# Two layers of attention and feed-forward on one core: value products in three chunks, a later copy of the outputs, and another end of the first layer

## What was changed

In the second block, the four value products of a quad (kb = 0 to 3) are issued behind n = 0, 1 and 2 of the even step as 1 + 1 + 2, where they stood as 2 + 2 behind n = 0 and 1. ScalarE's copy of their sums stands one step later, behind the copy of the maxima's rows, and the queue of SyncE is reordered, with the store of the outputs last; the late units with attention move by one quad and the two with values go ahead of them. In the last turn of the first layer's loop, batch 6's statistics stand ahead of the last tile's work, GpSimd's shift of the tile stands behind the last masking, ten matmuls into `pv_bank` are added behind the keys' scores, and the normalization of batch 6 goes to the second block, on GpSimd behind n = 1 of its first step.

```diff
...
                     causal(g - 1, 4)
-                if q is not None:
+                if q is not None and g < QUADS:
                     shift_tile(q)
                     causal(g - 1, 5)
+                if g == QUADS:
+                    shift_tile(q)
                 if u == 3 and ok(y1):
...
                         causal(g, n)
-                if u == 0 and ok(y2):
+                if u == 0 and ok(y2) and g < QUADS:
                     normalize(1, y2)
...
                     magic_tile(q)
+                if g == QUADS:
+                    statistics(1, y2)
                 if u == 3 and ok(a):
...
                     add_tile(q)
-                if u == 0 and ok(y2):
+                if u == 0 and ok(y2) and g < QUADS:
                     statistics(1, y2)
...
                     turn_input(0, a)
+                if g == QUADS:
+                    pe.wait_ge(O_copied, g - 1)
+                    keep_warm(nc, pv_bank, identr, 10)
                 fill(g, 3)
...
 
-LATE = {0: ("X", 6), 1: ("A", 0), 2: ("X", 7), 3: ("Q", 6), 4: ("K", 6), 5: ("A", 1), 6: ("V", 6), 7: ("Q", 7), 8: ("K", 7), 9: ("A", 2),
-        10: ("V", 7), 13: ("A", 3), 17: ("A", 4), 21: ("A", 5), 25: ("A", 6), 29: ("A", 7)}
+LATE = {0: ("X", 6), 1: ("A", 0), 2: ("X", 7), 3: ("Q", 6), 4: ("K", 6), 5: ("V", 6), 6: ("A", 1), 7: ("Q", 7), 8: ("K", 7), 9: ("V", 7),
+        10: ("A", 2), 14: ("A", 3), 18: ("A", 4), 22: ("A", 5), 26: ("A", 6), 30: ("A", 7)}
 LATE_STORES = 16 * 3
...
                 done, due, coming = (LATE.get(quad, ("", 0)) for quad in (g - 1, g, g + 1))
-                if due[0] == "A":
-                    store_rden(due[1])
-                if g > 0:
-                    sp.wait_ge(O_copied, g)
-                    store_outputs(sp, o_d, O, g - 1, o_out[(g - 1) % 2])
-                if due[0] == "A":
-                    load_share(due[1])
-                if coming[0] == "A" and coming[1] > 0:
-                    load_attention(coming[1])
-                if done[0] in ("Q", "K"):
-                    store_parts(*done)
                 x = 2 * g // B + 2
                     load_expert(sp, wst, experts, x, w_in)
+                if done[0] in ("Q", "K"):
+                    store_parts(*done)
+                if due[0] == "A":
+                    store_rden(due[1])
+                if coming[0] == "A" and coming[1] > 0:
+                    load_attention(coming[1])
+                if due[0] == "A":
+                    load_share(due[1])
+                if g > 0:
+                    sp.wait_ge(O_copied, g)
+                    store_outputs(sp, o_d, O, g - 1, o_out[(g - 1) % 2])
             sp.wait_ge(O_copied, QUADS)
...
 
-            def normalize():
-                pool.wait_ge(var_ready, 1)
+            def normalize(b):
+                if b == 7:
+                    pool.wait_ge(var_ready, 1)
                 nc.gpsimd.tensor_tensor(kept.rstd[:, :], kept.veps[:, :], kept.minus_half[:, :], ALU.pow).then_inc(rstd_ready, 1)
-                pool.wait_ge(rstd_ready, 1)
-                pool.wait_ge(late_ready, LATE_TURN["X", 6])
+                pool.wait_ge(rstd_ready, b - 5)
+                if b == 7:
+                    pool.wait_ge(late_ready, LATE_TURN["X", 6])
                 for t in range(NT):
-                    ins = nc.gpsimd.tensor_scalar(kept.xn[:, t, :], xs[:, bass.ds(7 * N + t * D, D)], kept.mv[:, t, 0:1],
+                    ins = nc.gpsimd.tensor_scalar(kept.xn[:, t, :], xs[:, bass.ds(b * N + t * D, D)], kept.mv[:, t, 0:1],
                                                   kept.rstd[:, t:t + 1], ALU.subtract, ALU.mult)
...
                     if odd and n == 0 and due == ("X", 7):
-                        normalize()
+                        normalize(7)
+                    if not odd and n == 1 and due == ("X", 6):
+                        normalize(6)
 
...
                         copy_mrow(g + 1)
+                    if odd and n == NC - 1 and g > 0:
+                        outputs(g - 1)
                     hi(NC * i + n)
                         read_late(*LATE[g])
-                    if not odd and n == NC - 1 and g > 0:
-                        outputs(g - 1)
                     if splits and n in (1, 2):
...
                     here.inc(nc.vector.bn_stats(kept.stats[:, t, :], xs[:, bass.ds(7 * N + t * D, D)]))
+                dve.wait_ge(xn_ready, 1)
                 here.ready()
...
                 if kind == "X":
-                    if b == 7:
-                        pe.wait_ge(xn_ready, 1)
+                    pe.wait_ge(xn_ready, b - 5)
                     for t in range(NT):
...
                     scores_and_keys(g, c if c < UNITS_A_QUAD else None, c - 1 if 0 < c <= UNITS_A_QUAD else None)
-                    if back and n == 0:
-                        PV(g - 1, 0)
-                        PV(g - 1, 1)
-                    if back and n == 1:
+                    if back and n < 2:
+                        PV(g - 1, n)
+                    if back and n == 2:
                         PV(g - 1, 2)
```

## The program it belongs to

```python
x = L0_attn_encodings                                   # [8, 512, 128]
xn = layernorm(x)
x = x + attention0(xn) + quantized_ffn(xn)              # 16 heads of 8, causal softmax
xn = layernorm(x)
# second attention: sim = q k^T, causal; e = exp(sim - rowmax); out = (e v) / (sum(e) + 1e-8), then @ Wo.T
# experts:          acc += (silu(xn @ Wg[x]) * (xn @ Wu[x])) @ Wd[x]   for x in 0..7
x = x + attention1(xn) + experts(xn)
```

## Baseline

| what | value |
|---|---|
| device time, median of 3 runs (lowest to highest) | 1353.41 us (1352.67 to 1355.34) |
| profiled execution: its time, its span | 1358.98 us, 1357.2 us |
| TensorE busy, share of the span | 1289.3 us, 95% |
| VectorE, ScalarE, GpSimd busy | 72%, 61%, 55% |
| first matmul of the second block starts at | 516.59 us |
| 550 to 1330 us: TensorE matmuls of the scores (L134) waited for VectorE's maxima (L169) | 8.1 us in all, 30 times |
| 550 to 1330 us: TensorE matmuls of the gate and up products (L1562) waited for VectorE's L1422 | 1.3 us in all, 7 times |

### One profiled run, no edit

The page is one execution under the profiler, slowest core; times in us unless marked ns, Lnnn a source line. Parts: engine busy times, 40 slices in busy tenths (PEclk is TensorE's granted clock), DMA queues, the critical chain, the costliest instruction groups (busy, mean ns, idle before and its releaser), DMA issues. The chain is left out here.

```text
span 1357.2 us, 23492 instructions
## 1 busy us (share of the span) xinstructions
PE 1289.3 (95%) x8320; PEld 773.8 (57%) x8328; DVE 980.6 (72%) x2338; ACT 824.3 (61%) x1235; POOL 744.0 (55%) x890
## 2 busy tenths in 40 slices
PE   7899999999999987999999999999999999999996
PEld 5444545554454444656666666666666666666664
DVE  4676777777776666777777777777787788787764
ACT  2456676666765654666566666566566566566561
POOL 6154465655655444665655655655655655655551
PEclk9899999999998897999999999999999999999998
DMA  6222233324433230111211211111111110101002
GB/s 189 67 86 79 88 116 104 123 93 138 128 102 110 72 104 28 42 43 61 66 43 52 73 44 37 42 43 38 42 44 37 41 51 31 42 28 30 18 16 86
DMA packets 57682, 90.93 MB, mean 67 GB/s; under 512 B 12087, under 2 KB 23356, under 8 KB 57566
## 3 DMA queue, kind: packets, MB, share of 16 engines
q1 hardware_dynamic: 56414, 88.91, 21.0%
q10 hardware_dynamic: 1152, 0.52, 0.2%
HBM read 43.75 MB, written 44.53 MB: 65 GB/s over the span
## 5 line engine op out<-in xcount | busy, mean ns | idle before, releaser
L1262 POOL TENSOR_TENSOR a_h_lo<-a_h,a_h_hi 128x512 fp32r<-128x512 f32 x256 | 328.7, 1284 | 139.1 <-ACT a_h_hi L1341 135.8
L193 POOL TENSOR_SCALAR_AFFINE_SELECT E<-E 128x256 f32<-128x256 f32 (+1 forms) x384 | 194.6, 509 | 346.4 <-ACT E L1349 199.4
L702 DVE TENSOR_REDUCE mx<-bank_pair 128x2 f32<-128x1024 f32 (+3 forms) x264 | 209.5, 818 | 117.5 <-PE bank_pair L950 116.2
L1422 DVE SCALAR_TENSOR_TENSOR a_h<-a_h,bank_pair 128x512 f32<-128x512 f32 x256 | 175.5, 686 | 164.1 <-ACT a_h L1337 164.0
L1349 ACT ACTIVATE E<-bank_pair 128x1024 f32<-128x1024 f32 (+1 forms) x192 | 169.6, 883 | 105.2 <-PE bank_pair L141 105.0
L169 DVE CUSTOM_DVE_ANT_0 bank_pair<-bank_pair,mask 128x512 f32<-128x512 f32 x496 | 230.3, 516 | 0.0
L1341 ACT ACTIVATE a_h_hi<-a_h 128x512 fp32r<-128x512 f32 x256 | 161.6, 631 | 110.8 <-DVE a_h L1428 110.8
L134 PE MATMUL bank_pair<-st 24*128 24x512 f32 (+3 forms) x1024 | 201.6, 390 | 21.0 <-DVE mx L169 8.4
L790 ACT ACTIVATE E<-bank_pair 128x1024 f32<-128x1024 f32 (+1 forms) x192 | 168.3, 878 | 69.7 <-PE bank_pair L141 68.1
L1337 ACT ACTIVATE a_h<-bank_pair 128x512 f32<-128x512 f32 x256 | 151.3, 591 | 77.7 <-PE bank_pair L1564 75.4
L1428 DVE TENSOR_TENSOR a_h<-a_h,bank 128x512 f32<-128x512 f32 x256 | 175.9, 687 | 26.7
(11 more groups left out here) (203 smaller groups left out, 2294.7 us busy)
## 6 DMA issues: line engine op xcount, KB each, us to landing
st<-stack_d SPq DMA_DIRECT2D x256, 96.0 KB
o_d<-O SPq DMA_DIRECT2D x64, 256.0 KB, 2.1
stack_d<-l_q_k_hi SPq DMA_DIRECT2D x56, 256.0 KB, 3.2
stack_d<-l_q_k_lo SPq DMA_DIRECT2D x28, 256.0 KB, 3.4
st<-ms SPq DMA_DIRECT2D x128, 8.0 KB
wst<-wg_in SPq DMA_DIRECT2D x8, 256.0 KB, 3.2
wst<-wu_in SPq DMA_DIRECT2D x8, 256.0 KB, 3.1
wst<-wd_in SPq DMA_DIRECT2D x8, 256.0 KB, 3.6
```

The lines of the kernel that those rows point to most:

```text
L193: return nc.gpsimd.affine_select(out=part, in_=part, compare_op=ALU.is_ge, fill=0.0, base=0, pattern=pattern, channel_multiplier=-1)
L702: ins = nc.vector.tensor_reduce(out, pair[:, :, col:col + width(kb)], AX.X, ALU.max)
L1262: nc.gpsimd.tensor_tensor(h_lo[:, q % RH, :], h[:, q % RH, :], h_hi[:, q % RH, :].bitcast(F32), ALU.subtract).then_inc(h_lo_ready, 1)
L1422: nc.vector.scalar_tensor_tensor(hq, hq, 1.0, g_bank[:, :], ALU.add, ALU.mult).then_inc(silu_ready, 1)
```

## A guess before measuring

TensorE was taken to bound both places: waiting at a sinking clock at the first layer's end, stalling in the second layer. About 10 us plus 8 us made 18 us, hence 1335.5 us, range 1326 to 1346 us.

## Measured

Change in run time: -1.6%.

The changed kernel takes 1331.13 us (median; 1329.19 to 1332.62) against 1353.04 us of the kernel before, measured beside it (1351.3 to 1355.34): 21.9 us less, a ratio of 0.9836 with a 95% interval of 0.9816 to 0.9857. It is faster.

What follows compares the result with a forecast made beforehand.

Steps and rivals of the forecast that it cites:

- between the layers (9.8 us forecast): End of the first layer and start of the second block: all terms there together, given as about 10 us.
- in the quads (8 us forecast): Second layer: only TensorE's stalls can go, 0.25 us net a quad, over 31 quads 8 us.
- The wait between the layers: Behind the last tile's add: batch 6's statistics and normalization no longer hold the second block; 5.9 us go.
- The clock at the second block's start: Second block's start: full clock without the long gap, about 2.5 us; batch 6's normalization on GpSimd may cost 1 us.
- The shift behind the masking 1 us, the ten added matmuls 1.4 us: First layer's end: GpSimd's later shift gives 1 us; matmuls in idle time keep the clock up, about 1.4 us more.
- The copy of the outputs ahead of a tanh: Second layer: the 0.59 us copy delays a ready tanh, then VectorE; TensorE stands 0.27 us for a maximum.
- The size, forecast 0.25 us net a quad: Second layer: net gain from stalls that go, 0.25 us a quad, over 31 quads 8 us.
- The value products in three chunks: Second layer: products at n = 2 give VectorE time where it is behind; one more switch costs about 0.1 us.
- The way to the other side: SyncE's queue: keys' scores may wait 0.9 us each quad, 28 us lost against 18 gained, 1363 us; slower 0.06.

## Afterwards

### Why the prediction was right in its outcome, and where two of its steps were not

The measured time of 1331.13 us lies in the range of 1326 to 1346 us that was forecast, 4.4 us under the forecast of 1335.5 us. The main cause: half of the gain, 10.44 us, lies between the two layers, where a serial chain and the low clock that it left behind are gone; the other half, 10.89 us over 30 quads (a quad is four heads of a batch, and is counted here from one of ScalarE's copies of the maxima's rows to the next), is one ScalarE copy of 0.59 us that no longer stands ahead of a tanh. Of what the forecast was short, 0.6 us lie between the layers (9.8 us forecast) and some 3 us in the quads (8 us forecast). With that copy alone put back the kernel took 1342.23 us, and with the normalization alone put back 1339.47 us.

- **The wait between the layers, forecast 5.9 us.** Right. Statistics and normalization of batch 6 stood behind the last tile's add, with every engine waiting for them at the blocks' meeting. From the add to the second block's first matmul it was 6.51 us before and is 0.62 us after; putting the normalization back made it 6.52 us again.
- **The clock at the second block's start, forecast 2.5 us less 1 us for the moved normalization.** Right in kind, 0.7 us small. TensorE had idled 6.5 us and its granted clock was 0.50, the lower of its two levels (1.2 GHz), from the block's start at 516.6 to about 525 us (0.50 in the windows from 516 to 524 us, 0.87 in the next); after the change it is 1.00 (2.4 GHz) from the start. With the normalization put back, 2.24 us came back behind the first matmul. The Trainium skill ("TensorE: Matmul & The Clock Gate", Part 1: The HAM clock gate) says that a gate sets the array's clock by how busy it was lately and that the default is the throttled state; by that rule, the trace agrees: 0.50 after the idle stretch, 1.00 without it.
- **The shift behind the masking 1 us, the ten added matmuls 1.4 us.** Right in sum (2.30 us measured); how it divides isn't settled. The last value products come in two groups. In the kernel before, the first group took 3.11 us, at the low clock, and the second 0.84 us, at the full one, so the forecast rightly counted the first only. With all of the change but the ten matmuls the groups took 3.18 and 1.30 us, and with them 1.69 and 0.84 us, and the passage between the layers was 1.98 us longer without them. The earlier masking let the products start 1.02 us earlier, but as the low clock then lasted into the second group, the last tile's add came only 0.32 us earlier (9.25 us behind ScalarE's last copy of the maxima's rows in the first layer, where it was 9.57 us). Whether the clock's return would fall so in another run was not measured.
- **The copy of the outputs ahead of a tanh.** Right, and the whole of the second layer's part. In ScalarE's order the copy stood ahead of the tanh; the gate's bank was ready, the copy ran first, and the tanh, VectorE's multiplication and VectorE's maxima each came later by it, until TensorE stood waiting for a bank of scores. TensorE waited so 30 times, 8.1 us in all, and now 6 times. With the copy moved past the tanh, by one instruction, the 30 quads took 750.64 us; with it ahead of the tanh, 762.06 us.
- **The size, forecast 0.25 us net a quad.** The term that was mis-sized: it measured 10.89 / 30 = 0.36 us net. The forecast took about a quarter of a microsecond from the one wait that it looked at, 0.27 us ahead of a score matmul, and for quads like that one it is near: from the 5th to the 11th quad, without the 8th, the change saves 0.20 to 0.26 us each. What it had not looked at are the six quads in which an expert's weights are split. There the late VectorE held a gate matmul too, which started 0.57 us after the matmul before it where the steady spacing is 0.23 us, and the change saves 3.81 us in them, 0.63 us each. With the copy moved past the tanh alone, these six gained 0.50 us each and the other 24 quads 0.35 us each.
- **The value products in three chunks, forecast to give VectorE time where it is behind, for about 0.1 us a quad.** The price was right and the gain too seldom. With two chunks again the kernel took 1331.81 us and the 30 quads 749.87 us, 0.8 us less than with three. The third chunk saved 0.95 us in the six quads with a split and 0.67 us in the second quad, and cost 2.41 us in the other 23. Its price shows in the products themselves, too: they took 1.62 + 0.77 = 2.39 us a quad as two chunks and 0.97 + 0.77 + 0.77 = 2.51 us as three, which is 0.12 us more.
- **The way to the other side, the outputs' store ahead of the maxima's load in the queue, 1363 us.** It didn't come: no transfer of the maxima stands among what TensorE waited for. The copy of the outputs follows that of the maxima's rows at once, so the load of the maxima is issued 1.49 us after the start of the rows' copy (1025.70 to 1027.19 us in one quad), where before it was 0.61 us (1052.45 to 1053.06 us). Those 0.9 us fit in. The queue's order was not changed alone.

How the profile points there: TensorE was 95% busy before and 96% after, and that share hid both halves. The Trainium skill ("Perfetto Trace Analysis", Identifying the Most-Contended Engine) warns that TensorE's busy share is no good measure of how near it is to its limit, as pipelined instructions look smaller in the trace; this case shows it from the other side too, with 22 us gained at a share that moved by one point. The same page (Optimization Strategy) says of the same gap repeating on the engine that should be saturated that it can mean too few buffers. Here such a gap, a wait of 0.27 us, thirty times, had another cause: with the buffers unchanged, moving one instruction of another engine took all but six of them away.

### What to carry to other kernels

Look for the smallest wait that repeats once an iteration, follow it back through the other engines to an instruction that stands ahead of a ready one in its engine's order, and move only that: one place can be enough (11.4 us here for one instruction). Then look at the iterations that are not like the one you followed: six of 30 gave 0.63 us here where 0.25 us was forecast. At a meeting of all engines, ask what the last chain computes and whether the next block needs it at once; here the wait was paid twice, 5.9 us itself and 2.2 us in the clock behind it. And undo the parts one by one: the part that gave this change its name cost 0.8 us in sum, though it helped in seven of 30 quads.

### What the runs showed of the hardware that was not expected

**The six waits that stay look alike.** They stand in the quads in which an expert's weights are split. ScalarE's timeline after, in such a quad, and then TensorE's:

```profile
916.23 0.63 ACT L1352 ACTIVATE a_h_hi<-a_h 128x512 fp32r<-128x512 f32 x1
916.75 0.62 ACT L1338 ACTIVATE a_w_hi<-wst 128x512 fp32r<-128x512 f32 x1
917.27 0.59 ACT L1348 ACTIVATE a_h<-bank_pair 128x512 f32<-128x512 f32 x1
```

```profile
920.96 0.38 PE L134 MATMUL bank_pair<-st 24*128 24x256 f32 x1 [0.27 <-DVE mx L169]
```

A copy of 0.62 us for the next expert's weights (L1338) stands ahead of the same tanh, and 3.7 us later TensorE waits its 0.27 us. This split comes once per expert, six times in the window. That it is the cause is read from the order and the times alone: moving it was not tried.

**The same code can run 9 us longer before any of the change.** Up to ScalarE's last copy of the maxima's rows in the first layer all kernels are the same, yet in the eight profiles that copy stands at 491.0 to 491.5 us (two), 495.1 to 495.3 us (three) and 500.4 to 500.6 us (three, the kernel before among them). Two windows of the kernel before, and the same two after, where the code stands 3 to 9 us earlier in the run:

```profile
432.00:436.00 4.00, 4.00 (x17) 2.16 (x19) 3.11 (x6) 1.59 (x2) 2.88 (x4) 0.50 0.36 100
464.00:468.00 4.00, 3.83 (x20) 1.81 (x18) 2.65 (x5) 1.45 (x3) 3.13 (x5) 0.50 0.55 149
```

```profile
432.00:436.00 4.00, 4.00 (x51) 2.13 (x43) 3.25 (x5) 1.55 (x3) 2.25 (x4) 1.00 0.01 4
464.00:468.00 4.00, 3.49 (x20) 1.76 (x20) 1.27 (x4) 2.75 (x5) 0.16 (x2) 1.00 0.08 23
```

TensorE's clock fell to its lower level twice in the one execution, while it was busy for most of each window, and not in the other. Just ahead of the two falls it was busy for 3.45 us of the window from 428 to 432 us and 3.27 us of that from 460 to 464 us; after, it was busy for only 3.33 us of the window from 452 to 456 us, and the clock stayed at 1.00. The Trainium skill ("TensorE: Matmul & The Clock Gate", Part 1) says that how many matmuls one and the same kernel has at the low clock as it starts varies from run to run. These profiles show such a variation in mid-kernel too, and that copy's start differs by up to 9.6 us between profiles. Why the clock falls at these places in one run and not in another stays open. It is the reason for reading a difference of 10 us from stretches between fixed points and not from two spans.
